# Rounded down projection: seven of 21 tiles of each chunk in three passes

### What is the reference?

```python
x = x + 0.5 * ffn(layernorm(x))
x = x + attention_block(layernorm(x))     # 16 heads, causal, its own residual
x = x + 0.5 * ffn(layernorm(x))
# ffn, for each token: 32 experts (64 wide), 6 chosen by routing, 16 anchors (32 wide),
# and one shared expert (64 wide)
g = einsum('th,ehi->tei', x, w_gate); u = einsum('th,ehi->tei', x, w_up)
eo = einsum('tei,eih->teh', silu(g) * u, w_down)
routed = einsum('te,teh->th', cw, eo)
out = routed + shared + 0.1 * anchor
```

### What does the change do?

The down weights of the first seven tiles are split once into a rounded high part (ScalarE) and a remainder (GpSimd). In each chunk, for tiles 0 to 6, ScalarE rounds `z` into one of four buffers after the SiLU of the next tile, GpSimd subtracts it from `z` to form the remainder, and TensorE does three rounded passes in place of the fp32 one. The buffers are the q and k buffers of attention. Tiles 7 to 20 are as they were.

```diff
@@ -96,7 +96,8 @@
         bias = sb("bias", [P, E])
         wg = [sb(f"wg_{n}", [P, HC], F32R) for n in ("hi", "lo")]
         wu = [sb(f"wu_{n}", [P, HC - P], F32R) for n in ("hi", "lo")]
-        wd = sb("wd", [P, HC])
+        wd = sb("wd", [P, HC - GT * P])
+        wd_parts = [sb(f"wd_{n}", [P, GT * P], F32R) for n in ("hi", "lo")]
         stage = sb("stage", [P, 2, 3, GT * P])
         stage_flat = stage[:, :, :, :].rearrange("p a b c -> p (a b c)")
         attn_w = stage_flat[:, 0:3 * H * DK].rearrange("p (w c) -> p w c", w=3)
@@ -155,6 +156,7 @@
         cwT = sb("cwT", [ROWS, CH])
 
         qk = [[sb(f"{m}_{n}", [P, 2, CH], F32R) for n in ("hi", "lo")] for m in "qk"]
+        z_parts = [[t[:, i, :] for t in qk[n] for i in (0, 1)] for n in (0, 1)]
         ctx_sum = sb("ctx_sum", [P, CH])
         yT = sb("yT", [P, CH])
         outT = yT
@@ -185,6 +187,7 @@
         wd_loads = [sem(f"s_wd_load{k}") for k in range(W_GROUPS)]
 
         spread_loads = [sem(f"s_spread{k}") for k in range(NSPREAD)]
+        wd_split_hi, wd_split = sem("s_wd_split_hi"), sem("s_wd_split")
         wsplit_hi = [sem(f"s_wsplit_hi{k}") for k in range(W_GROUPS)]
         wsplit = [sem(f"s_wsplit{k}") for k in range(W_GROUPS)]
 
@@ -295,7 +298,8 @@
 
             def load_down(sp, k):
                 cols = slice(k * GT * P, (k + 1) * GT * P)
-                sp.dma_start(wd[:, cols], wd_in[:, cols]).then_inc(wd_loads[k], 16)
+                dst = stage[:, 0, 2, :] if k == 0 else wd[:, (k - 1) * GT * P:k * GT * P]
+                sp.dma_start(dst, wd_in[:, cols]).then_inc(wd_loads[k], 16)
 
             def load_x(sp, c):
                 sp.dma_start(x[:, c * TB:(c + 1) * TB, :],
@@ -353,6 +357,7 @@
 
             for k in range(W_GROUPS):
                 sp.wait_ge(wsplit[k], 2)
+            sp.wait_ge(wd_split, 1)
             for w, src in enumerate((wq_in, wk_in)):
                 sp.dma_start(attn_w[:, w, :], src).then_inc(s["attn_w_loaded"], 16)
             sp.dma_start(wo[:, :].rearrange("p (j d) -> p j d", d=P),
@@ -408,12 +413,19 @@
                 m.then_inc(s["gate_up_ps"], 1)
 
             def down(g, j, first):
-                pe.wait_ge(s["z_done"], tiles(g, j))
                 if j == 0 and not first:
                     pe.wait_ge(s["y_evac"], g)
+                if j < GT:
+                    pe.wait_ge(s["z_lo"], g * GT + j + 1)
+                    if first and g == 0 and j == 0:
+                        pe.wait_ge(wd_split, 1)
+                    mm3(pe, psY, [w[:, j * P:(j + 1) * P] for w in wd_parts],
+                        [t[j % 4] for t in z_parts], j == 0, False).then_inc(s["down_ps"], 1)
+                    return
+                pe.wait_ge(s["z_done"], tiles(g, j))
                 if first and g == 0 and j % GT == 0:
                     pe.wait_ge(wd_loads[j // GT], 16)
-                pe.matmul(psY, wd[:, j * P:(j + 1) * P], z[part_slot(j)], start=j == 0,
+                pe.matmul(psY, wd[:, (j - GT) * P:(j - GT + 1) * P], z[part_slot(j)], start=j == 0,
                           stop=j == HT - 1, skip_group_check=True).then_inc(s["down_ps"], 1)
 
             def post_yT(g):
@@ -751,6 +763,11 @@
                 act.wait_ge(s["down_ps"], tiles(g, HT - 1))
                 nc.scalar.activation(yT[:, :], psY, ACT.Copy).then_inc(s["y_evac"], 1)
 
+            def z_high(g, j):
+                act.wait_ge(s["z_done"], tiles(g, j))
+                nc.scalar.activation(z_parts[0][j % 4], z[part_slot(j)], ACT.Copy) \
+                    .then_inc(s["z_hi"], 1)
+
             def split_hi(k, ws=range(2)):
                 act.wait_ge(w_loads[k], 32)
                 for w in ws:
@@ -791,6 +808,13 @@
                             .then_inc(s["silu_done"], 1)
                     if j == 2 and not first:
                         y_copy(g - 1)
+                    if setup and j == 2:
+                        act.wait_ge(wd_loads[0], 16)
+                        nc.scalar.activation(wd_parts[0][:, :], stage[:, 0, 2, :], ACT.Copy) \
+                            .then_inc(wd_split_hi, 1)
+                    lag = 2 if setup else 1
+                    if 0 <= j - lag < GT:
+                        z_high(g, j - lag)
                 if first:
                     row_std(2 if setup else STD_FFN)
 
@@ -1408,9 +1432,21 @@
                 nc.gpsimd.tensor_tensor(dst[1][:, c], stage[:, k % 2, w, 0:c.stop - c.start], f32(dst[0][:, c]),
                                         ALU.subtract).then_inc(wsplit[k], 1)
 
+            pool.wait_ge(wd_split_hi, 1)
+            nc.gpsimd.tensor_tensor(wd_parts[1][:, :], stage[:, 0, 2, :], f32(wd_parts[0][:, :]),
+                                    ALU.subtract).then_inc(wd_split, 1)
             for w in range(2):
                 split_lo(2, w)
             pool.wait_ge(s["small_loaded"], 16)
+
+            def z_low(g, j):
+                pool.wait_ge(s["z_hi"], g * GT + j + 1)
+                nc.gpsimd.tensor_tensor(z_parts[1][j % 4], z[part_slot(j)], f32(z_parts[0][j % 4]),
+                                        ALU.subtract).then_inc(s["z_lo"], 1)
+
+            for g in range(NC):
+                for j in range(GT):
+                    z_low(g, j)
 
             for w in range(3):
                 pool.wait_ge(s["aw_hi"], w + 1)
@@ -1431,6 +1467,10 @@
             for n in range(NC * HP // 2):
                 norm(n, 0)
                 norm(n, 1)
+
+            for g in range(NC, 2 * NC):
+                for j in range(GT):
+                    z_low(g, j)
 
 
 def kernel(L0_attn_x, L0_attn_Wq, L0_attn_Wk, L0_attn_Wv, L0_attn_Wo, L0_ffn_gate_weight,
```

### Where does the old version spend its time?

The page is one execution under the profiler, slowest core; times in us unless marked ns, Lnnn a source line. Parts: engine busy times, 40 slices in busy tenths (PEclk is TensorE's granted clock), DMA queues, the critical chain, the costliest instruction groups (busy, mean ns, idle before and its releaser), DMA issues.

```text
span 1463.5 us, 27264 instructions
## 1 busy us (share of the span) xinstructions
PE 1426.8 (97%) x9616; PEld 951.9 (65%) x9616; DVE 1081.9 (74%) x2451; ACT 805.5 (55%) x1911; POOL 286.3 (20%) x585
## 2 busy tenths in 40 slices
PE   5999999999979999999999999999899999999998
PEld 4666666666656666666666666666566666666665
DVE  8888888888667676776767677767767877787775
ACT  4344344433457777777787777777644233323332
POOL 1000000000214344344444434434400000000000
PEclk9999999999999999999999999999999999999999
DMA  6543333333300000000000000000033433333332
GB/s 229 161 131 110 111 102 117 106 116 98 114 22 2 1 2 2 2 2 2 1 2 2 2 2 2 2 2 2 2 110 108 121 116 113 110 119 121 111 118 86
DMA packets 59024, 98.06 MB, mean 67 GB/s; under 512 B 6160, under 2 KB 15504, under 8 KB 58896
## 3 DMA queue, kind: packets, MB, share of 16 engines
q1 hardware_dynamic: 58896, 96.38, 21.1%
HBM read 92.68 MB, written 3.67 MB: 66 GB/s over the span
## 4 chain that ended last, share of the span: by engine, by line
PE 90%; DVE 4%; ACT 3%; issue 1%; POOL 0%; DMA 0%; SPq 0%; POOLq 0%; ACTq 0%; DVEq 0%
PE banks L416 19%; PE banks L199 14%; PE banks L201 13%; PE banks L200 13%; PE banks L552 10%; PE banks L517 9%; PE banks L538 6%; PE banks L565 3%; PE banks L527 2%; PE banks L375 2%; ACT work L843 1%; PE banks L387 1%; DVE q_lo L1273 1%; DVE work L1194 1%; POOL work L1428 0%
## 5 line engine op out<-in xcount | busy, mean ns | idle before, releaser
L787 ACT ACTIVATE work<-banks 128x512 f32<-128x512 f32 x320 | 190.9, 597 | 444.8 <-PE banks L201 440.8
L416 PE MATMUL banks<-work,wd 128*128 128x512 f32 x672 | 342.1, 592 | 0.3 <-DVE work L1168 0.2
L1194 DVE TENSOR_TENSOR work<-banks,work 128x512 f32<-128x512 f32 x320 | 220.8, 690 | 145.7 <-ACT work L787 141.3
L843 ACT ACTIVATE work<-banks,nmax 128x512 f32<-128x512 f32 (+3 forms) x512 | 263.7, 527 | 39.1 <-DVE nmax L1284 39.1
L1428 POOL TENSOR_SCALAR work<-work,rrec 128x512 f32<-128x512 f32 (+3 forms) x512 | 262.7, 542 | 0.0
L199 PE MATMUL banks<-xT_hi,wg_hi 128*128 128x512 f32 x336 | 248.4, 739 | 0.7 <-DVE wu_lo L1159 0.6
L1168 DVE TENSOR_TENSOR work<-work 128x512 f32<-128x512 f32 x320 | 225.3, 704 | 7.4 <-DMA work<-cw_rows 3.3
L1284 DVE TENSOR_REDUCE nmax<-banks 128x2 f32<-128x1024 f32 (+3 forms) x256 | 198.9, 818 | 9.9 <-PE banks L527 5.5
L1299 DVE COPY stage<-banks 128x1024 f32<-128x1024 f32 (+1 forms) x128 | 122.0, 953 | 59.0 <-PE banks L538 58.8
L416 PEld LDWEIGHTS banks<-work,wd 128*128 128x128 f32 x672 | 126.5, 189 | 33.7 <-issue 2.4
L201 PE MATMUL banks<-xT_hi,wg_lo 128*128 128x512 f32 x336 | 133.7, 398 | 0.0
(11 more groups left out here) (135 smaller groups left out, 2191.6 us busy)
## 6 DMA issues: line engine op xcount, KB each, us to landing
work<-cw_rows SPq DMA_DIRECT2D x320, 256.0 KB, 3.1
x<-in_x SPq DMA_DIRECT2D x8, 256.0 KB, 6.6
out_rows<-x SPq DMA_DIRECT2D x8, 256.0 KB, 2.2
cw_rows<-cwT SPq DMA_DIRECT2D x16, 96.0 KB, 1.9
stage<-in_w_gate SPq DMA_DIRECT2D x3, 448.0 KB, 4.9
wd<-in_w_down SPq DMA_DIRECT2D x3, 448.0 KB, 7.7
stage<-in_w_up SPq DMA_DIRECT2D x2, 448.0 KB, 6.5
stage<-in_wq SPq DMA_DIRECT2D x1, 512.0 KB, 4.0
```

The lines of the kernel that those rows point to most:

```text
L416: pe.matmul(psY, wd[:, j * P:(j + 1) * P], z[part_slot(j)], start=j == 0, stop=j == HT - 1, skip_group_check=True).then_inc(s["down_ps"], 1)
L787: nc.scalar.activation(silu[j % 2], psG[j % 3], ACT.Silu) \
L843: m = nc.scalar.activation(prob[:, p % 2, i, o:o + w], ps[:, i, so:so + w], ACT.Exp, bias=nmax[:, p % 2, i, qb:qb + 1], accum_out=rsum[:, ...
L1194: tt(gated[j % 3], psU[j % 3], silu[j % 2], ALU.mult) \
```

### How fast was the old version?

| | |
|---|---|
| median of 3 runs | 1465.37 us (1463.87 to 1465.82) |
| the profiled execution | 1465.29 us, span 1463.5 us |
| TensorE busy | 1426.8 us (97%) |
| VectorE busy | 1081.9 us (74%) |
| ScalarE busy | 805.5 us (55%) |
| GpSimd busy | 286.3 us (20%) |
| fp32 down projection (L416) | 342.1 us busy, 672 instructions |
| product with the routing weights (L1168) | 225.3 us busy, 320 instructions |
| mean granted TensorE clock | 0.996 |

### Faster or slower?

Run time went up by 0.9%.

| | before | after |
|---|---|---|
| median of 6 runs each | 1465.60 us (1463.87 to 1466.84) | 1477.62 us (1476.32 to 1482.84) |
| ratio to before | | 1.009, 95% interval 1.007 to 1.011 |
| profiled execution: time, span | 1465.29, 1463.5 us | 1478.65, 1476.4 us |
| GpSimd busy | 286.3 us | 444.4 us |
| start of the copy that ends chunk 0 of the first FFN | 77.63 us | 97.00 us |

The kernel became 0.9% slower. The lower half of the table cuts the two traces at ScalarE's copy of a finished chunk (`y_copy`). Chunk 0 of 16 lost 19.4 us, and the first chunk of the second FFN lost 1.7 us. The seven later chunks of each FFN gained 2.6 and 4.1 us together. That is 12.9 us in all, as between the spans.

What follows compares the result with a forecast made beforehand. TensorE was taken to bound the kernel where the change acts. From 1465.4 us, less 17.2 saved in down projections, plus 5.5 of first-FFN waits and 1 in the setup, came 1454.7 us, range 1446 to 1467.

Steps and rivals of the forecast that it cites:

- 1 us in the setup: At the kernel's start, the split of the down weights ahead of other splits was to add 1 us.
- TensorE's saving per tile: In each of 112 tiles, three rounded passes for the fp32 down projection save 0.154 us, 17.2 us in all.
- VectorE and GpSimd shut each other out: Per changed tile, the engines exclude each other: a subtraction can delay a VectorE product by 0.5 to 1.1 us.
- a chunk to gain 0.4 us net: In the first FFN, some 0.7 us of new TensorE waits per chunk, 5.5 us, set against the saving.
- the 8.6 us of the second FFN: Saving in the second FFN, nearly all kept because VectorE idles 83 of 340 us there, 11.6 per chunk.
- The rival I named: First FFN: product-to-product chain of 2.5 us per tile against 2.1 makes it slower, 1473 us; chance of slower 0.14.

### Why was the prediction wrong?

**The main cause, outright.** The kernel was forecast at 1454.7 us and took 1477.6. Chunk 0 of the first FFN lost 19.4 us (ScalarE's copy of the finished chunk, its end copy, starts at 97.0 us in place of 77.6), more than the 6.7 us that the seven later chunks of each FFN gained. There ScalarE stands in program order at new roundings whose input is late, and the two new steps close a loop over all engines that TensorE waits in. With chunk 0 alone put back to fp32 the kernel took 1464.8 us, level with before. That is still 10 us above the forecast: chunk 0 is 4.8 us late even then, the first chunk of the second FFN loses 1.7 us where I had it gain 1.1, and the seven chunks behind it gain 4.1 us in place of 7.5.

**The step that failed: "1 us in the setup".** I costed the setup as the one split of the down weights ahead of others. With chunk 0 in fp32 and the split kept, tiles 4 and 5 lost 2.2 us, so that split explains little of the 19.4. What I left out is that chunk 0 has an order of its own: 10.5 us were lost in tiles 4 and 5 of it (counted from 0) and 8.4 us in tiles 6 to 11. Two things happen in it:

- ScalarE runs in program order, and the new rounding stands ahead of SiLU and of the copy of the next input. The first product needs routing weights from a DMA, for which it waited until 29.8 us before; now it starts at 31.2 us, behind a VectorE split that GpSimd stretched from 1.08 to 3.01 us. ScalarE had been ready since 26.9 us. It stood 17.5 us at its roundings between 25 and 65 us, and TensorE 7.3 us for the copy behind the first two. With each rounding put one tile later, tile 6 started 3.5 us earlier. With both new steps shrunk to one column tiles 4 and 5 still lost 8.5 of the 10.5 us, and 2.2 of those came with the split alone; so here it is mostly waiting and not work.
- The down projection follows the product by one tile's gate and up. Before, SiLU, gating and product fitted; TensorE waited 0.2 us for a product. Rounding and subtraction add 0.6 and 1.3 us, and the loop closes over TensorE: tiles 6 to 11 took 24.4 us instead of 16.0. With TensorE's down projections alone issued one tile later they took 18.9 us; with the roundings later as well 17.6 us, and the end copy came at 87.0 us, with all work kept.

With both new steps shrunk to one column chunk 0 still lost 12.1 of 19.4 us, so most of the loss needs the waits alone. The width of the subtractions alone was worth 4.7 us, all of it in tiles 6 to 11 (24.4 to 19.0 us), where the steps are part of the loop. The first chunk of the second FFN has a start of its own too, and TensorE waits 1.5 us in it for the first subtraction; it took 53.8 us in place of 52.1.

**TensorE's clock.** The waits also cost clock. Between 20 and 60 us the granted clock was 0.78 and 0.79, against 0.91 and 1.00 before; 25 rounded passes between 20 and 100 us followed each other at 0.43 us, the 1.2 GHz level, against 8 before, where at 2.4 GHz it is 0.234. 17 times 0.196 is 3.3 us, part of the 19.4; with 14.1 us more waits it makes 17.4, and 2.0 us I leave unassigned. The Trainium skill, page "TensorE: Matmul & The Clock Gate", section "What's actually happening", says that low activity brings the array to half of its clock and activity brings it back; the trace agrees: the passes run at 0.43 us right behind a wait of 3.35 us, and at 0.234 where TensorE is kept busy.

**TensorE's saving per tile: right.** Forecast was 0.154 us for each of 112 tiles, 17.2 us. Undisturbed tiles take 2.10 instead of 2.26 us. With the subtraction cut to one column a later chunk took 47.79 instead of 48.90 us, 1.11 for seven tiles. The Trainium skill, page "FP8 and Floating Point Precision", section "TensorE Precision Notes", counts four passes for an fp32 product; the trace comes near, as an fp32 down projection took 0.86 us, 3.7 times the 0.234 of a rounded pass.

**VectorE and GpSimd shut each other out: right in kind, one size off.** I forecast 1.1 us for a subtraction and it takes 1.28. In the first FFN I expected a chunk to gain 0.4 us net and it gained 0.30 (48.90 to 48.60), 0.37 on the mean of the seven later ones. In the second I expected nearly the full 1.08 us and it gained 0.49 (48.90 to 48.41). The mis-sized term is the 8.6 us of the second FFN, 7.5 us for its seven later chunks, which measured 4.1. I took VectorE's idle time as a reserve, and as I read the trace it does not fall where the subtractions are; with the subtraction cut to one column the shortfall was gone. Late in the changed tiles one product, stretched from 0.69 to 1.68 us, keeps a rounding waiting 1.47 us, and the weights of the next down projection load 0.66 us late. How much of the shortfall is VectorE shut out, and how much the 1.28 us themselves in the chain, no run tells. I also took a chunk to last 47.5 us, 21 tiles of 2.26; it took 48.90, which moves VectorE's idle time per chunk by 0.3 us and changes nothing. The lines of one such collision in the second FFN:

```profile
1142.39 1.29 POOL L1444 TENSOR_TENSOR k_lo<-work,q_lo 128x512 fp32r<-128x512 f32 x1
1142.55 1.69 DVE L1192 TENSOR_TENSOR work<-work 128x512 f32<-128x512 f32 x1
```

The product started to be counted at 1142.55, could run only when the subtraction ended at 1143.68, and ended at 1144.24, 0.56 us later. The Trainium skill, page "SBUF — State Buffer", section "SBUF: two separate sides", states an exclusive lock held for the whole instruction between GpSimd and a VectorE operation with two SBUF inputs; the trace agrees, 1.69 instead of 0.69 us.

**The rival I named came near by luck.** As the way to be slower I gave a chain of product, rounding, subtraction and next product, 1473 us, with each chunk of the first FFN 2 us longer. The chain is real, but the seven later chunks of that FFN became 0.37 us shorter on the mean. It held TensorE up in chunk 0, and there ScalarE's waits in program order, which I had not named, cost about as much again.

### What carries over to other kernels?

A step put between a producer and a matmul must be read against the tightest distance in the whole program. Here that was in the first chunk of each FFN, which has an order of its own. Before adding work to an engine that has room, look at what stands behind it in that engine's program and when its input will be there: 0.6 us of rounding held ScalarE for 5 us. A steady gain of 0.3 to 0.5 us in each of 14 chunks did not pay for one such start.

### What was unexpected of the hardware?

Small VectorE operations are held up as much as large ones: while a subtraction ran from 1154.08 to 1155.36, a 64-column operation on SBUF data took 1.27 us, where it takes 0.22 otherwise; over the 16 times that the changed kernel runs this operation (L1050) the median is 1.27 us. A product with one operand in PSUM was not touched: VectorE's gating product (L1218) started at 1141.82 us, inside a subtraction that ran from 1140.98 to 1142.28, and took its usual 0.69 us. The small operation beside its subtraction, in the timeline:

```profile
1154.08 1.28 POOL L1444 TENSOR_TENSOR k_lo<-work,q_lo 128x512 fp32r<-128x512 f32 x1 [1.29 <-ACT q_lo L768]
1154.17 1.27 DVE L1050 TENSOR_TENSOR t<-sc 128x64 f32<-128x64 f32 x1
```

Attention, which none of the edits touches, took 654.3 us before, 652.8 after, and between 652.6 and 655.1 us in the profiled executions of the six experiments. This is as much as some of the differences in the totals, which is why the cut at the end of chunk 0 carries the argument; its cause stays open.
